# Reordering the first stage of an attention and routed feed-forward kernel: normalisation a group further ahead, transposes a step sooner, casts before the copies of v

**Trace summary.** The page is one execution under the profiler, slowest core; times in us unless marked ns, Lnnn a source line. Parts: engine busy times, 40 slices in busy tenths (PEclk is TensorE's granted clock), DMA queues, the critical chain, the costliest instruction groups (busy, mean ns, idle before and its releaser), DMA issues. The chain is left out here.

```text
span 1494.7 us, 33762 instructions
## 1 busy us (share of the span) xinstructions
PE 1383.6 (93%) x13020; PEld 453.8 (30%) x13020; DVE 1221.9 (82%) x2624; ACT 1282.0 (86%) x1631; POOL 338.9 (23%) x421
## 2 busy tenths in 40 slices
PE   6777699999999999999999999999999999998999
PEld 3443122223322223222322232222222322232226
DVE  5776788888888888888888888888888888888803
ACT  4554589999999999999999899999999999998991
POOL 2565126300110031000110121001100211004761
PEclk9999589999999999999999999999999999999999
DMA  5443211311221122111221122112211112113443
GB/s 180 141 141 131 102 39 33 86 51 47 63 64 48 49 61 62 50 49 42 63 65 51 47 67 66 50 47 62 63 49 47 51 56 60 35 40 121 72 66 120
DMA packets 81214, 102.35 MB, mean 68 GB/s; under 512 B 24353, under 2 KB 64689, under 8 KB 80542
## 3 DMA queue, kind: packets, MB, share of 16 engines
q1 hardware_dynamic: 63180, 69.15, 14.1%
q0 software_dynamic: 13296, 27.35, 8.2%
q10 hardware_dynamic: 4578, 3.71, 0.8%
HBM read 69.84 MB, written 25.46 MB: 64 GB/s over the span
## 5 line engine op out<-in xcount | busy, mean ns | idle before, releaser
L1267 ACT ACTIVATE probs<-st_ps 128x1024 f32<-128x1024 f32 x1024 | 1015.8, 1034 | 15.4 <-PE st_ps L1481 5.6
L1294 DVE TENSOR_REDUCE chunk_max<-wide_ps 128x1 f32<-128x512 f32 x1234 | 819.8, 686 | 148.9 <-PE wide_ps L1471 140.4
L1496 PE MATMUL o_ps<-probs,vh 128*32 128x256 f32 x8192 | 656.0, 392 | 18.5 <-ACT o_acc L1253 18.4
L1481 PE MATMUL st_ps<-q_st,k_st 51*128 51x512 f16 x2048 | 633.3, 383 | 0.0
L1471 PE MATMUL wide_ps<-k_st,q_st 48*128 48x512 f16 x1234 | 436.2, 385 | 7.8 <-DVE chunk_max L1294 4.3
L1471 PE MATMUL wide_ps<-f_st,q_st 48*128 48x512 f16 x742 | 285.2, 385 | 16.5 <-DVE chunk_max L1294 11.5
L1233 ACT ACTIVATE apart_abs<-wide_ps 128x512 f32<-128x512 f32 x371 | 225.3, 607 | 82.3 <-PE wide_ps L1471 55.9
L1496 PEld LDWEIGHTS o_ps<-probs,vh 128*32 128x32 f32 x8192 | 161.4, 108 | 367.0 <-issue 316.4
L1300 DVE CUSTOM_DVE_ANT_0 fold_sum<-wide_ps,apart_abs 128x512 bf16<-128x512 f32 x371 | 252.5, 681 | 2.0 <-PE wide_ps L1471 1.9
L1471 PEld LDWEIGHTS wide_ps<-k_st,q_st 48*128 48x128 f16 x1234 | 110.9, 93 | 303.4 <-issue 209.6
L1171 POOL COPY vh<-v_sb 128x256 f32<-128x256 f32 x32 | 12.6, 398 | 767.4 <-ACT o_acc L1253 758.1
(11 more groups left out here) (150 smaller groups left out, 765.8 us busy)
## 6 DMA issues: line engine op xcount, KB each, us to landing
q_st<-qk_parts SPq DMA_DIRECT2D x192, 64.0 KB
k_st<-qk_parts SPq DMA_DIRECT2D x192, 64.0 KB
qk_parts<-parts SPq DMA_DIRECT2D x16, 512.0 KB, 3.4
ffn_sorted<-y_tile SPq DMA_DIRECT2D x40, 128.0 KB, 2.0
xn<-xn_sb SPq DMA_DIRECT2D x8, 512.0 KB, 3.3
o_t<-o_acc SPq DMA_DIRECT2D x128, 32.0 KB
rden_t<-rden SPq DMA_DIRECT2D x32, 128.0 KB, 2.8
v_sb<-in_L_attn_x_dram SPq DMA_DIRECT2D x4, 1024.0 KB, 10.3
```

The costliest lines, as they stand in the source:

```text
L1267: nc.scalar.activation(probs[kt % P_BUFS][:, half * (L // 2):(half + 1) * (L // 2)], st_ps[half][:], ACT.Exp, scale=scale).then_inc(exp_do ...
L1294: nc.vector.tensor_reduce(maxima[:, qt, j:j + 1], wide_ps[k % WIDE][:], AX_X, ALU.max).then_inc(wide_read, 1)
L1481: mm = nc.tensor.matmul(st_ps[half][:, c * 512:(c + 1) * 512].rearrange("p (c q) -> p c q", c=2), k_st[u][HALF:HALF + RA, kt * P:(kt + 1) ...
L1496: last = nc.tensor.matmul(o_ps[VW * c:VW * (c + 1), half * OQ:(half + 1) * OQ], vh[u][:, kt, :], probs[kt % P_BUFS][:, q:q + OQ], start=(k ...
```

**Starting point.**

| what | value |
|---|---|
| time, median of 3 | 1497.64 us (1497.14 to 1501.57) |
| the profiled execution's own time | 1496.5 us |
| its span | 1494.7 us |
| TensorE matmul busy, over the span | 1383.6 us (93%) |
| VectorE busy | 1221.9 us (82%) |
| ScalarE busy | 1282.0 us (86%) |
| GpSimd busy | 338.9 us (23%) |
| in the window 80 to 100 us: TensorE, VectorE, ScalarE, GpSimd | 15.56, 15.22, 11.37, 11.93 us of 20 |
| issue to landing: load of x, store of the normalised x | 4.3, 3.3 us (medians, 20 to 145 us) |

**Computes.**

```python
xn = _layernorm(x, axis=-1)
x = x + attn(xn, w_qkv, b_qkv, w_out, b_out) + ffn(xn, tile_sigs, W, b)

# attn
qkv = x @ w_qkv + b_qkv
q, k = apply_rope(q), apply_rope(k)
w = softmax(einsum('bhqd,bhkd->bhqk', q, k * scale))
o = einsum('bhqk,bhkd->bhqd', w, v)
return o @ w_out + b_out

# ffn: each token goes to one expert
scores = einsum('bsd,td->bst', x, sign(tile_sigs))
idx = argmax(scores, axis=-1)
return take(einsum('bsd,tde->bste', x, W) + b, idx)
```

**Patch.** The steps at which statistics and normalisation are done are now listed in `NORM_STEPS`: in group 0 those of group 1 in steps 0 and 1, as before, and in every group those of the group after the next in steps 2 and 3, rather than those of the next group in steps 0 and 1. On VectorE they stand behind the products and the sum of their step. TensorE's transposes for the next group stand in step 2 of a group rather than 3. On ScalarE the casts to the high part stand in front of the copies of v and of the transposed x. No operation, tile or buffer is added or dropped.

```diff
+    NORM_STEPS = ((0, True, 1), (2, False, 2))
...
             def step(i, s):
-                if exists(i, s - 1):
-                    take_v(i, s - 1)
                 if s % MB == 0 and group_exists(i, s + 2 * MB):
                     load_x(i, s + 2 * MB)
-                if s % MB == 3 and group_exists(i, s + MB):
-                    copy_xt(i, s + MB)
                 if exists(i, s - 4):
                     hi_part(i, s - 4)
                 if folds(i, s - 5):
                     fold_hi(i, s - 5)
-                if s % MB == 0 and group_exists(i, s + MB):
-                    std_dev(i, s + MB)
-                if s % MB == 1 and group_exists(i, s + MB):
-                    normalise_x(i, s + MB)
+                if exists(i, s - 1):
+                    take_v(i, s - 1)
+                if s % MB == 3 and group_exists(i, s + MB):
+                    copy_xt(i, s + MB)
+                for at, first, ahead in NORM_STEPS:
+                    if (s % MB == at and (group(i, s) == 0 or not first)) and group_exists(i, s + ahead * MB):
+                        std_dev(i, s + ahead * MB)
+                    if (s % MB == at + 1 and (group(i, s) == 0 or not first)) and group_exists(i, s + ahead * MB):
+                        normalise_x(i, s + ahead * MB)
                 if s % MB == 1 and group(i, s) + 1 < GROUPS:
                     scale_tables(group(i, s) + 1)
...
             def step(i, s):
-                if s % MB == 0 and group_exists(i, s + MB):
-                    norm(i, s + MB)
                 if exists(i, s - 1):
                     products(i, s - 1)
                 if exists(i, s - 3):
                     rope_sum(i, s - 3)
-                if s % MB == 1 and group_exists(i, s + MB):
-                    norm_rest(i, s + MB)
+                for at, first, ahead in NORM_STEPS:
+                    if (s % MB == at and (group(i, s) == 0 or not first)) and group_exists(i, s + ahead * MB):
+                        norm(i, s + ahead * MB)
+                    if (s % MB == at + 1 and (group(i, s) == 0 or not first)) and group_exists(i, s + ahead * MB):
+                        norm_rest(i, s + ahead * MB)
...
                 if exists(i, s):
                     project(i, s)
-                if s % MB == MB - 1 and group_exists(i, s + MB):
+                if s % MB == 2 and group_exists(i, s + MB):
                     transposes(i, s + MB)
                 if exists(i, s - 1):
                     project_v(i, s - 1)
```

**Outcome.** Run time stayed within half a per cent, down by 0.39%.

| | before | after |
|---|---|---|
| time, median of 12 | 1497.91 us (1494.76 to 1501.57) | 1492.06 us (1489.08 to 1493.75) |
| ratio of after to before | | 0.9961, 95% interval 0.9952 to 0.9970 |
| the profiled execution's own time, its span | 1496.5, 1494.7 us | 1492.27, 1490.4 us |

A forecast was written before the change was run, and what follows sets the result against it. The prediction took TensorE to set the first stage's pace, with VectorE close behind. Six groups at 13.7 us instead of 94.58 us in all save 12.4 us, rounded down to 11.6 us, giving 1486 us (1479 to 1496 us).

The forecast's parts named there:

- the first hole: First stage, TensorE's 1.44 us wait before the transposes for the normalised x; predicted to close, in the long groups too.
- the second: First stage, TensorE's 1.51 us wait before the next group's first projection, for copies of the transposed x; predicted to stay.
- the 13.3 us allowed: First stage, what TensorE alone would allow per group: about 14.73 - 1.44 = 13.3 us.
- most of this idle time: First stage, VectorE's 31.5 us of idling for GpSimd's low parts; most was expected to go.
- 13.7 us a group: First stage, the predicted time of each group after the change, with VectorE close behind TensorE.
- 12.4 us: First stage, the predicted saving over six groups, 94.58 - 6 x 13.7, nearly all reaching the end.
- the sum: First stage, the predicted saving: 94.58 - 6 x 13.7 = 12.4 us, rounded down to 11.6 us.
- The other side: ScalarE waits at the earlier normalisation for a store or late x, some 2.5 us per group; slower by over 0.3%: 0.05.
- The 1503 us: Whole kernel, the time named if ScalarE waited some 2.5 us in each of six groups beyond what is saved.

**Why the prediction had the sign right and the size double.**

**The main cause of the outcome.** VectorE's products overwrite the buffer of four steps before and so wait for GpSimd's low part, which waits for ScalarE's cast. In the kernel before VectorE waited 31.5 us for it, and this lateness reached TensorE through the normalised x. The change shortened the wait to 19.9 us and gave the normalised x a group of slack: 5.85 us were gained. What stayed of the wait kept VectorE, and with it TensorE, at more than 14 us a group and took the rest. The changed kernel with four more buffers, so that VectorE never waits for a low part, took 1486.77 us, and all six groups took 13.08 us; the kernel before with those buffers alone, and nothing moved, took 1483.51 us against 1497.05 us.

**Right: the first hole closes and the second stays.** The prediction said that the 1.44 us hole before the transposes goes and the 1.51 us hole after them stays, since the copy of the transposed x still stands behind a copy of v. Both are so: no transposes of the six groups waited, and two of the six groups took 13.08 us, where a regular group had taken 14.73 us, even less than the 13.3 us allowed.

**Wrong: "most of this idle time" of VectorE would go.** This is the step that failed. The prediction put VectorE's wait for the low parts down to the copies of v that stood in front of ScalarE's casts, expected most of it to go with them, and took 13.7 us a group, 82.2 us for six. They took 85.68 us, so they saved 8.90 us and not 12.4 us. In the kernel before, 12.5 of the 31.5 us came behind a copy of v that waited for TensorE. The other 19.0 us came behind the normalisation, which holds ScalarE for 2.07 us and waits for VectorE's mean before that; in two groups the scaling of the tables stood there as well. The timeline of that kernel shows a stop of each kind in one group, 1.11 us behind the copy of v and 2.35 us behind the normalisation:

```profile
99.14 0.37 ACT L526 COPY v_sb<-pair_ps 128x256 f32<-128x256 f32 x1 [1.93 <-PE pair_ps L864]
...
99.62 0.62 ACT L535 CAST parts<-qcos 128x512 f16<-128x512 f32 x1
...
101.64 0.75 DVE L711 SCALAR_TENSOR_TENSOR qcos<-pair_ps,bqk_raw,cos_sb 128x512 f32<-128x512 f32 x1 [1.11 <-POOL parts L609]
...
105.34 2.07 ACT L509 ACTIVATE xn_sb<-x_sb,mean_part,rstd 128x256 f32<-128x256 f32 x4 [2.64 <-DVE mean_part L683]
...
107.64 0.62 ACT L535 CAST parts<-qcos 128x512 f16<-128x512 f32 x1
...
109.58 0.75 DVE L711 SCALAR_TENSOR_TENSOR qcos<-pair_ps,bqk_raw,cos_sb 128x512 f32<-128x512 f32 x1 [2.35 <-POOL parts L609]
```

In the changed kernel the stops behind a copy of v fell to 4.4 us, but those behind the normalisation only to 15.5 us: it was put right in front of the cast of the next step 0, in most groups with a wait of 1.0 to 1.2 us for the mean, and VectorE stopped there in each of the six groups, for 2.02 us at least. With the casts moved and nothing else, the normalisation in its old place, VectorE stopped behind it too, for 2.02 us. The prediction looked at the copies of v in front of the casts and not at the normalisation, which stands in front of one before and after. No run took it out of the way of the casts, so how much that alone would give is open. With normalisation ahead and early transposes alone the kernel took 1490.52 us, with the order of the casts alone 1490.11 us, with both 1492.06 us: the halves do not add.

**What it looked like was not what it was.** In the changed kernel ScalarE waited up to 2.30 us for the moments in front of its copies, and TensorE twice stood still for 2.6 to 2.9 us. Moving the square root behind the copies left the six groups at 84.29 us and the wait at 2.30 us, at a cast instead. ScalarE's wait was a sign of a late VectorE, and so was TensorE's hole before the transposes in the kernel before, which the prediction put down to the place of the normalisation.

**A cost that was not in the sum: the clock after a long hole.** After the holes of 2.86 and 2.63 us four projections took 3.78 and 3.52 us instead of 1.98, at a mean granted clock of 0.50 (59.90 to 63.70 us, the lower of its two levels, 1.2 and 2.4 GHz) and 0.54 (103.30 to 107.00 us), and the groups that began so took 16.12 and 14.78 us, 3.04 and 1.70 us above the 13.08 us of the shortest groups. Yet the traces do not show that the 3.04 us were lost to the clock, for VectorE was the slower one. These lines of its timeline in the kernel after show the statistics of three groups; 55.30 us was the start of those before them:

```profile
69.92 1.40 DVE L669 BATCH_NORM_STATS2 stats<-x_sb 128x6 f32<-128x256 f32 x4
...
84.49 1.40 DVE L669 BATCH_NORM_STATS2 stats<-x_sb 128x6 f32<-128x256 f32 x4
...
98.71 1.40 DVE L669 BATCH_NORM_STATS2 stats<-x_sb 128x6 f32<-128x256 f32 x4
```

They came 14.62 us apart over the first slow stretch and 14.57 and 14.22 us apart at full clock, and TensorE's first projections at 59.90, 89.10 and 103.30 us followed the statistics by 4.59 to 4.61 us each time. In the last of the six groups no statistics are left to wait for, and there the 1.70 us do count. So of the 85.68 - 6 x 13.08 = 7.2 us above six such groups, VectorE's pace took about 5.5 us and the slow clock about 1.7 us, an estimate from these times.

**Smaller terms that were not in the sum.** Group 1 is still normalised in steps 0 and 1 of group 0, but is transposed a step sooner, so TensorE waited 1.18 us, and the first of the six groups began at 32.40 rather than 31.12 us; with the transposes in their old place it began at 31.03 us (order of the casts alone) and 30.96 us (eight buffers alone). So with eight buffers normalisation ahead and early transposes gained nothing: the kernel took 1485.39 us with them and 1483.51 us without, in intervals that overlap. At the end of the stage 1.0 us went: the lead was 7.62 us at the last group and 6.63 us at the start of the next stage. Of this 6.63 us, 5.85 us are found in the medians. So 12.4 - 3.5 - 1.3 - 1.0 - 0.8 = 5.8 us. Where the last 0.8 us went is open: the spans of the two profiled executions, 1494.7 and 1490.4 us, differ by only 4.3 us.

**The other side did not come.** The prediction's way to a slower kernel was a ScalarE that waits for a late x or for the store of the normalised x. Neither wait appears in the groups; ScalarE's one wait for a store is the 6.77 us at the end of the stage, for the store of the parts, and it was 6.51 us before. The 1503 us named for this case do not follow from their terms: six waits of 2.5 us beyond what is saved are 15 us above the kernel before, about 1513 us.

**A gap that came back in every group.** In the kernel before, TensorE waited 1.44 to 2.53 us before the transposes of each of the six groups. The Trainium skill, Perfetto Trace Analysis, section Optimization Strategy, says that consistent bubbles on the engine that should be saturated can mean that there is not enough SBUF or PSUM for the next tile, and names the number of buffers. The trace agrees as to the number of buffers, though the tile was one of VectorE's: with eight buffers in place of four the gap was gone without any reordering.

**What to carry to other kernels.**

When an engine in front waits at the same place in every group, follow the chain of waits back until an engine waits for a buffer rather than for data; here that was two engines behind the visible hole, and more buffers were worth 13.5 us where the reordering gave 5.9 us. Before moving a block of work on an engine that runs in order, list what the block stands in front of in its old place and in its new one, and price the wait that it brings along. Two reorderings that relieve the same wait should not be added up.

**What the runs showed of the hardware.**

The granted clock of the kernel after fell to a mean of 0.85 of full speed from 60 to 80 us and 0.91 from 100 to 120 us, the two stretches behind its long holes, while it was 1.00 over 20 to 120 us in the changed kernel with eight buffers, where no hole in that stretch is longer than 1.51 us:

```profile
60.00:80.00 20.00, 18.49 (x51) 10.27 (x52) 13.65 (x28) 12.02 (x30) 12.88 (x13) 0.85 0.62 192
...
100.00:120.00 20.00, 15.86 (x49) 8.60 (x48) 15.72 (x26) 11.62 (x29) 15.80 (x15) 0.91 0.30 99
```

These are windows of the kernel after (busy time of TensorE, its weight loads, VectorE, ScalarE and GpSimd, then the clock). Yet not every such hole was followed by a slow stretch: in the run with the square root a step later, the first projections behind three holes of 2.67 us took 3.65, 1.99 and 3.34 us. And with the order of the casts alone they took 2.96 us behind a hole of only 2.03 us, at a mean clock of 0.65.

VectorE's sum of two buffers took 0.68 us alone and up to 1.62 us beside GpSimd's work in the kernel after; in this timeline of the kernel after it took 1.26 us, since GpSimd's subtraction ran until 52.70:

```profile
51.54 1.16 POOL L612 TENSOR_TENSOR parts<-qcos,parts 128x512 f16<-128x512 f32 x1
...
51.99 1.26 DVE L724 TENSOR_TENSOR qcos<-qcos,qsin 128x512 f32<-128x512 f32 x1
```

From 52.70 to the end at 53.25 it is 0.55 us, near the 0.68 us of a sum alone, as if it had stood still meanwhile. The Trainium skill, SBUF — State Buffer, section Who interferes with whom, says that a VectorE instruction with two inputs in SBUF contends with a GpSimd instruction that reads SBUF, and that the order of issue decides which of the two blocks. The trace agrees for these sums; the products, which have one of their inputs in PSUM, stayed at 0.72 to 0.75 us in every run.
